# The second layer's projections taken in attention-group order, with the shared experts split around the first half of the routed blocks

## What was changed

The 32 tiles of the second layer are numbered by `token_tile`, so that projections, routing and attention tables hold all 8 sequences of group 0 first, then group 1 and so on; a half of the routing is now groups 0 and 1, or 2 and 3. TensorE does two projections and then half a shared unit, from block 2 on. Scores of group 0 stand between the projections' evictions on VectorE, and `positions(0)` and two scores of group 1 in `prepare`. Shared units 12 to 15 run between routed groups 11 and 12 (`LATE`), and `add_shared(6)` and `add_shared(7)` stand around two scores of group 2 in the attention loop. Four of the seven ramps lie in the scattered rows instead of `hT_all`, so the first ramps wait for the first half's scatter. `xgT` has one buffer instead of two, `yg` two instead of three. `join(g)` waits for the gather of its own half. Left out of the diff: the same renumbering where rows are normalized and projections kept, and the waits of TensorE that follow from the order.

```diff
@@ -1171,7 +1171,8 @@
-    RX, RY = 4, 3
+    RX, RY = 4, 2
+    LATE = 12
@@ -1211,17 +1212,17 @@
     xg = sb("xg", [P, RX, QUAD, XW])
-    xgT = sb("xgT", [P, 2, NTOK])
+    xgT = sb("xgT", [P, NTOK])
     yg = sb("yg", [P, RY, QUAD, P])
...
     at = HT * HD
...
-    prod = [sb("prod", [P, at])[:, :], early[:, 0:at]]
+    prod = [sb(f"prod{k}", [P, at])[:, :] for k in range(2)]
@@ -1270,11 +1271,11 @@
     def shared_done(u):
-        return u + 1
+        return u + 1 if u < LATE else GROUPS + u + 1
     def routed_done(n):
-        return NS + n + 1
+        return (LATE if n < GROUPS else NS) + n + 1
@@ -1287,13 +1288,17 @@
     def ramp(n):
         w = NB - n
-        of, lo = {1: (hT_all, 2 * at), 7: (hT_all, 2 * at + HT * (NB - 1)), 2: (hT_all, 3 * at), 6: (hT_all, 3 * at + HT * (NB - 2)),
+        of, lo = {1: (sent, 0), 7: (sent, HT * (NB - 1)), 2: (sent, at), 6: (sent, at + HT * (NB - 2)),
                   3: (ramps, 0), 4: (ramps, HT * (NB - 3)), 5: (ramps, HT * (NB - 3 + NB - 4))}[n]
...
+    def token_tile(k):
+        return (k // QUAD % 2 * HB + k % QUAD) * NT + k // NB
     def group(t, g, lo, hi):
-        return t[:, :, :].rearrange("p (s g) c -> p g s c", g=NT)[:, g, :, lo:hi]
+        return t[:, g * NB:(g + 1) * NB, lo:hi]
@@ -1387,7 +1392,7 @@
                     if c == 1:
...
                     for k in range(HTILE):
-                        i = h * HTILE + k
+                        i = token_tile(h * HTILE + k)
                         pool.indirect_dma_start(x_all[:, i * P:(i + 1) * P], None, ys[h][:, :], bass.IndirectOffsetOnAxis(index[:, h, c, k:k + 1], 0),
                                                 compute_op=ALU.add).then_inc(gathered[h][c], 16)
@@ -1512,7 +1522,8 @@
             def add_shared(b):
                 v.wait_ge(d_full, shared_done(NSH * b + NSH - 1))
-                v.tensor_tensor(tok(x_all, b), w_bank, tok(x_all, b), ALU.add).then_inc(shared_added, 1)
+                x = x_rows(b // 2)[:, b % 2 * HB:(b % 2 + 1) * HB, :]
+                v.tensor_tensor(x, w_bank.rearrange("p (s d) -> p s d", s=HB), x, ALU.add).then_inc(shared_added, 1)
...
                 v.wait_ge(w_loaded, 16 * NW)
@@ -1562,6 +1573,8 @@
                             used[k % 2] = dve_att, att.mark(last)
             def scores(g, s0, s1):
+                if s0 == 0:
+                    v.wait_ge(pj_free, NB * (g + 1))
                 products(g, s0, s1, queries_keys, lambda s: sc[:, s, :, :])
@@ -1630,9 +1643,7 @@
             def join(g):
                 v.wait_ge(kept, 2 * (g + 1))
-                if g == 0:
-                    for h in range(2):
-                        v.wait_ge(gathered[h][1], 16 * HTILE)
+                v.wait_ge(gathered[g // 2][1], 16 * HTILE)
                 v.tensor_tensor(x_rows(g), x_rows(g), group(qkv, g, 0, P), ALU.add).then_inc(joined, 1)
@@ -1648,36 +1659,47 @@
                 factors_back()
...
                 keep_side_weights()
-                for b in range(NB):
-                    for t in range(NT):
-                        keep_projections(b, t)
-                        if b > HB and t == 0:
-                            add_shared(b - HB - 1)
-                    if b == HB - 1:
-                        logits(0)
-                    if b == HB:
-                        choose(0)
-                    if b == HB + 1:
-                        dispatch(0)
-                add_shared(HB - 1)
+                for b in range(2):
+                    keep(b)
+                for s in range(4):
+                    scores(0, s, s + 1)
+                    keep(2 + s // 2, s % 2 * 2, s % 2 * 2 + 2)
+                logits(0)
+                add_shared(0)
+                scores(0, 4, 5)
+                keep(4, 0, 2)
+                choose(0)
+                scores(0, 5, 6)
+                keep(4, 2, 4)
+                add_shared(1)
+                dispatch(0)
+                for s in range(6, 8):
+                    scores(0, s, s + 1)
+                    keep(5, s % 2 * 2, s % 2 * 2 + 2)
+                add_shared(2)
+                keep(6)
+                keep(7)
                 logits(1)
-                scores(0, 0, 2)
+                add_shared(3)
+                positions(0)
                 choose(1)
-                add_shared(HB)
-                add_shared(HB + 1)
+                scores(1, 0, 1)
+                add_shared(4)
+                scores(1, 1, 2)
                 dispatch(1)
+                add_shared(5)
             def attend():
-                scores(0, 2, 4)
-                add_shared(HB + 2)
-                scores(0, 4, 6)
-                add_shared(HB + 3)
-                scores(0, 6, 8)
                 for g in range(NT):
                     more = g + 1 < NT
-                    positions(g)
-                    if more:
-                        scores(g + 1, 0, 2)
+                    if g > 0:
+                        positions(g)
+                        if g == 1:
+                            add_shared(6)
+                        if more:
+                            scores(g + 1, 0, 2)
+                        if g == 1:
+                            add_shared(7)
                     slopes(g)
...
                     if more:
@@ -1727,15 +1750,16 @@
             def keep_block_input(n):
                 act.wait_ge(g_full, n + 1)
-                ge(act, u_full, n - 1)
-                act.activation(xgT[:, n % 2, 0:blocks_of(n) * P], t_bank[:, 0:blocks_of(n) * P], ACT.Copy).then_inc(g_kept, 1)
+                ge(act, u_full, n)
+                act.activation(xgT[:, 0:blocks_of(n) * P], t_bank[:, 0:blocks_of(n) * P], ACT.Copy).then_inc(g_kept, 1)
             def block_silu(n):
                 act.wait_ge(u_full, n + 1)
-                if n == 0:
-                    act.wait_ge(d_full, NS - 1)
-                ge(act, v_full, n)
+                if n % GROUPS == 0:
+                    act.wait_ge(d_full, routed_done(n) - 2)
+                else:
+                    act.wait_ge(v_full, n)
                 w = blocks_of(n) * HID * P
                 act.activation(hid_rows[:, 0:w], u_bank[:, 0:w], ACT.Silu).then_inc(u_kept, 1)
@@ -1760,6 +1784,10 @@
             def make_ramps(g):
                 act.wait_ge(pos_done, g + 1)
+                if g == 0:
+                    for c in range(2):
+                        act.wait_ge(scattered[0][c], 16 * HTILE)
+                ge(act, wa_full, 2 * g)
                 for n in range(1, NB):
                     act.activation(ramp(n), pos[:, :, :, 0:NB - n], ACT.Relu, bias=minus[:, n:n + 1]).then_inc(ramp_ready, 1)
@@ -1795,44 +1823,60 @@
             deviations()
             normalize(0)
-            for b in range(HB):
-                normalize(b + 1)
+            normalize(1)
+            for b in range(2):
                 keep_hidden_input(b)
-            for b in range(HB + 1, NB):
-                normalize(b)
-            keep_hidden_input(HB)
+                normalize(b + 2)
+            keep_hidden_input(2)
+            normalize(4)
+            silu(0)
+            keep_hidden_input(3)
+            normalize(5)
+            silu(1)
+            keep_hidden_input(4)
             exponentials(0)
-            for b in range(HB, NB):
-                silu(NSH * (b - HB))
-                if b + 1 < NB:
-                    keep_hidden_input(b + 1)
-                silu(NSH * (b - HB) + 1)
+            normalize(6)
+            silu(2)
+            keep_hidden_input(5)
+            silu(3)
+            normalize(7)
+            silu(4)
+            silu(5)
+            keep_hidden_input(6)
+            gates(0)
+            silu(6)
+            keep_hidden_input(7)
+            silu(7)
             exponentials(1)
-            for u in range(NS // 2, NS):
+            for u in range(NS // 2, LATE):
                 silu(u)
-            for n in range(2 * GROUPS):
+            make_ramps(0)
+            for n in range(GROUPS):
                 routed(n)
-                if n == 1:
-                    gates(0)
-                if n == 3:
-                    make_ramps(0)
-                if n == 7:
+                if n == 2:
                     exponentiate(0)
+                if n == 6:
+                    attention_out(0, 0)
+                if n == 8:
+                    gates(1)
                 if n == 10:
-                    attention_out(0, 0)
-                if n == 12:
-                    gates(1)
                     attention_out(0, 1)
-                if n == 13:
+            for u in range(LATE, NS):
+                silu(u)
+                if u == LATE + 1:
                     make_ramps(1)
-                if n == 17:
+            for n in range(GROUPS, 2 * GROUPS):
+                routed(n)
+                if n == GROUPS:
                     exponentiate(1)
-                if n == 20:
+                if n == GROUPS + 4:
                     attention_out(1, 0)
-                if n == 22:
```

(111 more changed lines are left out.)

## What the kernel has to compute

```python
xn = _layernorm(x)
x = x + attn(xn) + ffn(xn)
# attn: S, B = 8, 512. Each of the 512 positions attends over the 8 sequences, 16 heads of 8;
#   logits = q.k * scale, gates = sigmoid(logits), pos = reversed cumsum(gates) over the 8 keys,
#   logits += an embedding interpolated at pos; softmax, times v, times Wo
# ffn: 14 routed experts, top 2 of each token, and 2 shared ones that every token takes;
#   each expert: silu(rmsnorm(x) @ W1 (128x256)) @ W2 (256x128)
```

## Baseline

| quantity | value |
|---|---|
| device time, median of 3 runs (lowest, highest) | 1143.56 us (1140.23, 1146.02) |
| the profiled execution | 1136.91 us |
| its span in the profile | 1135.2 us |
| busy over the span: TensorE, VectorE, ScalarE, GpSimd | 907.2, 861.6, 662.5, 407.6 us |
| VectorE busy in 780 to 800, 800 to 820, 820 to 840, 840 to 860 us | 5.13, 14.21, 11.98, 11.07 us |
| VectorE busy in 1020 to 1040, 1040 to 1060, 1060 to 1080 us | 19.86, 19.79, 19.67 us |
| TensorE busy in the same three | 0.00, 2.31, 4.08 us |
| VectorE's longest wait behind 780 us, ended by the sigmoid of group 0 on ScalarE | 13.23 us |

### Profiler output for the unedited kernel

How to read it: one execution, slowest core, us unless ns; L and a number is a source line. 1 busy time by engine, 2 the same in 40 slices (tenths; PEclk the granted TensorE clock), 3 DMA queues, 4 the chain that set the end, 5 groups by cost and what they waited for, 6 DMA issues and landing times. The chain is left out here.

```text
span 1135.2 us, 16627 instructions
## 1 busy us (share of the span) xinstructions
PE 907.2 (80%) x4902; PEld 524.1 (46%) x4902; DVE 861.6 (76%) x1911; ACT 662.5 (58%) x1438; POOL 407.6 (36%) x349
## 2 busy tenths in 40 slices
PE   3899999997999999999999995987988877850102
PEld 2677777764233333333333332665657757740101
DVE  6677776777888888888888861644574897899987
ACT  4888888852477777767777775511217837741120
POOL 5587877774500000000000000005646038828840
PEclk9999999998799999999999998898989978975555
DMA  4333331422423232322223100001214224512211
GB/s 141 76 71 65 71 71 29 93 52 91 104 44 58 44 66 42 52 44 43 43 44 60 28 1 20 1 1 33 60 46 118 76 70 87 117 39 30 28 16 74
DMA packets 80176, 63.84 MB, mean 56 GB/s; under 512 B 7954, under 2 KB 76512, under 8 KB 79840
## 3 DMA queue, kind: packets, MB, share of 16 engines
q1 hardware_dynamic: 68832, 54.45, 21.6%
q0 software_dynamic: 11264, 8.43, 4.2%
HBM read 37.81 MB, written 24.46 MB: 55 GB/s over the span
## 5 line engine op out<-in xcount | busy, mean ns | idle before, releaser
L905 DVE TENSOR_REDUCE mx<-banks 128x1 f32<-128x512 f32 x492 | 310.7, 684 | 53.7 <-PE banks L1026 52.4
L985 ACT ACTIVATE probs<-banks 128x512 f32<-128x512 f32 x512 | 273.5, 601 | 117.4 <-PE banks L1026 117.2
L1026 PE MATMUL banks<-ks,qs 74*128 74x512 bf16 x492 | 194.0, 397 | 1.9 <-DVE identb L895 1.4
L1026 PE MATMUL banks<-qs,ks 74*128 74x512 bf16 x512 | 192.4, 383 | 2.6 <-ACT probs L985 2.4
L1391 POOL DMA_INDIRECT x_all<-ys,index x64 | 121.7, 1901 | 92.6 <-DMA ys<-yg 70.4
L1026 PE MATMUL banks<-probs,vw 128*32 128x512 f32 x1024 | 137.2, 608 | 14.2 <-ACT oT L991 12.5
L541 ACT ACTIVATE w<-banks,C 128x128 f32<-128x128 f32 x384 | 109.9, 374 | 49.7 <-PE banks L621 48.9
L1026 PEld LDWEIGHTS banks<-ks,qs 74*128 74x128 bf16 x492 | 48.0, 98 | 154.5 <-DVE mx L905 119.1
L875 POOL COPY vw<-v_all 128x512 f32<-128x512 f32 (+1 forms) x8 | 4.9, 614 | 292.4 <-PE banks L1026 290.9
L1378 POOL DMA_INDIRECT xs<-rows,index x64 | 65.1, 1018 | 106.3 <-DVE gate_hi L1502 87.4
L314 POOL TENSOR_TENSOR w<-w 128x512 f32<-128x512 f32 x64 | 82.1, 1283 | 49.7 <-ACT w L541 43.6
(11 more groups left out here) (240 smaller groups left out, 1785.8 us busy)
## 6 DMA issues: line engine op xcount, KB each, us to landing
ks<-qk_parts SPq DMA_DIRECT2D x48, 192.0 KB
qs<-qk_parts SPq DMA_DIRECT2D x144, 64.0 KB
qk_parts<-split SPq DMA_DIRECT2D x48, 128.0 KB, 2.4
xs<-zrow SPq DMA_DIRECT2D x10, 580.5 KB, 7.5
xg<-xs SPq DMA_DIRECT2D x22, 258.0 KB, 3.4
ys<-yg SPq DMA_DIRECT2D x22, 256.0 KB, 2.4
w<-in_w SPq DMA_DIRECT2D x2, 2048.0 KB, 10.5
x_all<-in_x SPq DMA_DIRECT2D x8, 256.0 KB, 6.0
```

The lines of the kernel that those rows point to most:

```text
L905: v.tensor_reduce(mx[:, o, u:u + 1], s_bank[slot(par, o, u)], AX.X, ALU.max).then_inc(s_free, 1)
L985: act.activation(probs[:, s % 2, j, :], e_bank[slot(par, o, s * QUAD + j)], ACT.Exp, scale=SCALE).then_inc(exp_done, 1)
L1026: return nc.tensor.matmul(out, lhsT, rhs, start=start, stop=stop)
```

## Expected

VectorE was taken to bound the kernel from group 0's first ramp on. Group 1's ramps near 922 instead of 951.44, then 177 us less a few us of waits, gave a 30 to 40 us gain: 1106 us, range 1082 to 1128.

## On the chip

Change in run time: -4.0%.

The kernel became faster: 1098.78 us (median of 4 runs, 1096.63 to 1100.32) against 1144.79 us for the kernel before on the same chip (4 runs, 1140.23 to 1148.22), a ratio of 0.960 with a 95% interval from 0.956 to 0.964.

What follows compares the result with a forecast made beforehand.

Steps and rivals of the forecast that it cites:

- VectorE bounds the layer from the first ramps on, and none of its work is removed: On VectorE from 877.64 to 1128.55 us: nearly always busy; the change only moves the start of this work.
- The time is won because scores of group 0 need 8 tiles instead of 32 and fill VectorE's idle time: On VectorE during TensorE's projections: early scores and `positions(0)` help bring the ramps of group 0 some 50 us earlier.
- TensorE's reordering carries no term of the sum: On TensorE: no gain was counted for the new order; its second half should end in time for the last joins.
- Four units fewer ahead, 5.9 us each, bring unit 11 and with it the first ramps to 827 us: Shared units behind the projections: unit 11 at about 825, ramps of group 0 near 827, some 50 us earlier.
- VectorE then waits some 30 us for units 13 and 15, and the ramps of group 1 start near 922: Behind twelve routed groups: unit 13 near 914, unit 15 near 924, ramps of group 1 near 922 instead of 951.44.
- Behind those ramps 177 us remain: From the ramps of group 1 to the end: 177 us as before, less a few us of waits.
- The danger that the routed groups begin later: `dispatch(0)` behind six scores: routed groups begin 15 us later, unit 15 at 960, time 1152 us; slower had chance 0.06.

## Looking back

### Why the prediction was right or wrong

The prediction was 1106 us (1082 to 1128); 1098.78 us was measured, so direction and size were right. The reason given for it was mostly wrong, and the size was in part luck. Its terms add up to 29.4 us at the ramps of group 1 (951.44 to 922), and a few us of waits were to fall away behind them; the forecast took 37.6. Counted from the start of the layer those ramps came 47.4 us earlier, and behind them 7.3 us were lost instead.

The main cause of the gain is two-fold, and in both halves it is what stands ahead of a short piece of work in an engine's queue: ScalarE's sigmoid, ramps and exponentials behind its routed work, and, on VectorE, the additions that TensorE waits for behind the routing. At the end of the last addition, counted from the start of the layer, the change gained 40.2 us in the profiled executions. Undone one part after another, those were: 0.4 for the split of the shared units, 19.1 for the early attention of group 0 with ScalarE's new places for it, 18.3 for the alternation of two projections and half a unit on TensorE (with the order of evictions and activations that goes with it), and 2.4 for the new numbering, buffers and joins. The medians of the same kernels tell the same two large steps, 14.9 and 18.3 us, and 6.0 and 6.8 for the other two, 46.0 in all. The profiled execution of the kernel before was 7.9 us faster than its median, that of the changed kernel 1.5; whether the difference lies in this layer or ahead of it is not shown.

- *VectorE bounds the layer from the first ramps on, and none of its work is removed.* The second half is right: it was busy for 861.6 us before and 861.8 after, while from 720 to 820 us that rose from 55.26 to 86.64. The first held less than before: from the first ramps to the last addition it now took 269.7 us instead of 250.9, and VectorE was idle for 37.4 us of it instead of 20.1.
- *The time is won because scores of group 0 need 8 tiles instead of 32 and fill VectorE's idle time, and `positions(0)` no longer stands behind all of them.* This is the step that failed. With the early scores kept and ScalarE's sigmoid, ramps and exponentials put back behind routed groups, the end came at 408.1 us, against 405.3 with both put back: nothing won. With the scores late and ScalarE's places moved up it came at 389.7, against 386.2 with both early. So the places in ScalarE's queue bring back 15.6 us of the 19.1 without the early scores (10.2 of 14.9 in the medians). In the kernel before, VectorE waits 13.23 us for the sigmoid, the longest wait in that part, and I listed it without drawing on it. Moving up the work that waits doesn't help while what it waits for stays where it is.
- *TensorE's reordering carries no term of the sum.* Wrong: it was missing. In the old order TensorE stops for 3.46 and 5.85 us at the first matmul into the bank of the next shared units, until VectorE, busy with routing, adds the units before; behind the second stop its granted clock is 0.50 and a unit's second half takes 3.78 us instead of 2.05. With the old order put back alone into the changed kernel the first scatter came 18.9 us later and the last addition 19.5 us later (1118.89 us against 1098.78). How much of it are the stops? Up to the end of the last projection TensorE took 89.08 us in the old order and 72.80 in the new, with the scores late in both: 9.0 of the 16.3 us are less standing, and 7.3 are nearly the same matmuls at a mean granted clock of 0.97 instead of 0.89. Moving just the two additions ahead of the routing in the kernel before cut the stops from 9.3 to 5.0 us, brought the last projection 8.2 us forward and the end 4.3 us.
- *Four units fewer ahead, 5.9 us each, bring unit 11 and with it the first ramps to 827 us.* The moment was nearly right (819.21). The four units do stand in the way, since with all 16 ahead again the first ramps came 14.1 us later. But what VectorE ended last ahead of the ramps was its own routing, without a wait from 792.2 us on, and the step brings nothing to the end: with all 16 ahead the ramps of group 1 came 0.7 us earlier and the end was the same within 0.4 us. VectorE waits for units 13 and 15 either way, 14.18 us ahead of the ramps of group 0 or 18.48 us ahead of those of group 1.
- *VectorE then waits some 30 us for units 13 and 15, and the ramps of group 1 start near 922.* The mechanism was right, the size too large: 17.23 and 1.25 us, and 904.55. Most of the error lies in the routed groups ahead of the late units, which the prediction let run for 75 us, from 828 to 903. On the chain they began at 818.60 and gave way to the late units near 886.71: 9 us earlier, and 68 us long. From there to the addition of unit 13 it was 10.8 us (897.47 instead of 914, 11 in the prediction), and from unit 13 to unit 15 6.5 us instead of 10.
- *Behind those ramps 177 us remain.* A few us too few: 184.4 were measured (904.55 to 1088.95). In them VectorE waits 12.56 us, where it did not wait before, for the ramps of group 2, which ScalarE makes only behind routed group 22. This is the same kind of wait as the one for the sigmoid before.
- *The danger that the routed groups begin later* did not come: counted from the layer's start the first scatter began 9.2 us earlier and the first routed input was kept 32.3 us earlier. Part of it would have come without the alternation, with which I didn't connect it: there the first scatter began 9.7 us later than in the kernel before (82.3 against 72.6), and the first routed input was kept 18.8 us later than in the changed kernel, though still 13.5 us earlier than before.

Open: why the 8.2 us that the two additions brought at the last projection became 4.3 at the end; and whether ScalarE's earlier places alone, on the old numbering and without the alternation, would bring as much, which was not tried. The parts also act on each other: ScalarE's places were worth 15.6 us with late scores and 21.9 with early ones. The 0.4 us of the split rest on one profiled execution each; the medians with and without it (1098.78 and 1104.80) have overlapping intervals.

### What to carry to other kernels

When an engine that bounds the time waits for a short instruction of another (here a sigmoid of 1.06 us, waited for 13.23), look at what stands ahead of that instruction in its own queue, and move the instruction there; moving the waiting engine's earlier work forward alone only lengthened the wait here (13.24 to 17.75 us). When a matmul waits for its bank to be emptied, look at what stands ahead of the emptying on that engine. And when a change has four parts, give each its own term in the sum, also those that "only reorder", since a right total can stand on wrong parts.

### What the runs showed of the hardware that was not expected

- The price of a stop of TensorE went on behind it: after 5.85 us without a matmul the granted clock was 0.50, its lower level, in a window of 5 us, and the 16 matmuls and the projection that followed took 2.66 us more than the same ones did at 1.00 (3.78 + 2.01 against 2.05 + 1.08). Over the whole stretch of projections the matmuls of the old order took 7.3 us longer than those of the new, nearly as much as the additional standing (9.0).
- A single sigmoid among silus costs ScalarE a table load on each side, 1.28 us each, beside its own 1.06. These 3.6 us are paid at either place; the earlier one cut VectorE's wait for it from 13.24 to 2.48 us.
